# Routing lists of a two-feed-forward transformer block: sixteen tile one-hots by one broadcast comparison, the token number in the row one-hots

## Chip, cores and metric

One core of one Trainium2 chip runs the whole program in one launch. The metric is the device time of an execution in microseconds (us). TensorE (PE), VectorE (DVE), ScalarE (ACT), GpSimd (POOL) and the queue of SyncE (SP) each work through their own instructions in order and meet at semaphores.

## What is computed

The input is 8 batches of 1024 tokens of 256 numbers. A mixture-of-experts layer (16 experts, the best 2 for each token, 1280 places per expert), a causal attention and a second mixture-of-experts layer follow one another, each behind a layer norm and each added to its input:

```python
x = x + 0.5 * ffn(layernorm(x)); x = x + attn(layernorm(x)); x = x + 0.5 * ffn(layernorm(x))
# inside ffn:
logits = xf @ gate_w.T; top_vals, sel = top_k(sigmoid(logits), 2)
ranks = (cumsum(onehot, axis=0) taken at sel) - 1
slot = where(ranks < capacity, sel * capacity + ranks, none)
padded[slot] = x_rep          # the rows that each expert works on
```

For the experts, the kernel needs the inverse of `slot`: for each place the number of the token that sits there. That list is what the change is about.

## The kernel before

Four phases run one after the other: `route_phase` (routing of the first layer), `expert_phase`, `attention_phase` (which also adds up the first layer's result and routes the second layer), and `expert_phase` again. Routing goes by chunks of 1024 tokens, eight in all; a chunk has TPC = 8 tiles of P = 128 tokens, one token per partition, and TOPK = 2 picks per token. The places of all experts form NST = 160 tiles of 128 rows. `dve_place` turns the rank of each pick into a tile number `tilef` (0 to 159) and a row in the tile `lowf` (0 to 127), both 128 partitions x 2 picks x 8 tiles in float32.

The list of a chunk is a matrix product. For tile j and pick k, the stationary operand is a row one-hot (128 tokens x 128 rows) and the moving operand a tile one-hot (128 tokens x 160 tiles) that carries the token number instead of a 1. Sixteen such matmuls (`pe_list`, L536) add up in one PSUM bank to "row x tile -> token number"; `dve_list` (L551 to L555) takes the sum into `slots`.

The one-hots are made on two engines at the same time. `dve_onehots` makes, for each tile j, the row one-hot of pick 0 (L512, 128x128 float16, one comparison with a per-partition number) and both tile one-hots (L515, 128x160 float16, compared with `tilef` and multiplied by the token number: two per-partition numbers). `pool_onehots` makes the eight row one-hots of pick 1 on POOL (L524), once DVE has finished the chain of `dve_place`. PE takes them in the order j, k and waits for each: `onehots` counts L515, `row_onehots` counts L524.

The order around that, written out by hand for each engine:

- In `route_phase`, DVE's step for a chunk c is largest(c), list(c-1), choose(c), statistics of chunk c+2, place(c), onehots(c). PE's is the first gate matmuls of c+1, rank(c), the last gate matmuls of c+1, list(c). POOL's is the norm factors of c+2 (L177 to L184), then its eight row one-hots.
- In `attention_phase`, everything of a batch b stands in `body(b)`, and the routing of b-1 is spread over it. DVE makes place(b-1) and the one-hots of tiles 0 and 1 at the end of `body(b)`, between the low halves of the next q and k (L1545) and the last residual (L1581); tiles 2 to 7 follow in `body(b+1)`, two behind each low half of v (L1553). PE works off the list in step 0 of `body(b+1)`. POOL's order is row one-hots (L524) of b-1, eight gathers of expert rows (L1251), then at the head of `body(b+1)` the norm factors for the routing of batch b (L177 to L184), which ACT needs for the normed rows (L335), which PE turns (L346).
- At the end of `attention_phase` the last two chunks are routed with nothing beside them: onehots(6), list(6), the gate of chunk 7, choose, place, onehots(7), list(7), and `dve_finish` writes the index lists that the last phase gathers by.

Of the kernel before, what the change touches and what calls it, by code (L numbers as in the profile page):

```python
# [19 lines left out]
F16 = mybir.dt.float16  # L20
I32 = mybir.dt.int32
U32 = mybir.dt.uint32
ALU = mybir.AluOpType
# [3 lines left out]
P = 128  # L27
BATCH, SEQ, D = 8, 1024, 256
T = BATCH * SEQ
E, FF, TOPK = 16, 512, 2  # L30
# [3 lines left out]
TPC = SEQ // P  # L34
# [3 lines left out]
NST = E * TPE  # L38
# [11 lines left out]
PICKS = TOPK * TPC  # L50
# [8 lines left out]
def after(eng, sem, n):  # L59

    if not (isinstance(n, int) and n <= 0):
        eng.wait_ge(sem, n)  # L62


def stand_alone(eng, s):


    eng.sem_inc(s.stood_alone, 1)  # L68
# [118 lines left out]
class Router:  # L187
# [9 lines left out]
    def __init__(self, nc, ctx, s, name, source, rows, banks, last_banks=None, picks=False):  # L197
        def sb(n, shape, dt):
            return ctx.enter_context(nc.sbuf_tensor(f"{name}_{n}", shape, dt))

        def sem(n):
            return s.sems.enter_context(nc.semaphore(f"{name}_{n}"))

        self.nc, self.s, self.source, self.banks, self.last_banks = nc, s, source, banks, last_banks
        self.rows, self.picks = rows, picks
        self.CHAIN = 13 if picks else 11
        self.xc = sb("xc", [P, TPC, D], F32)
        self.xn = sb("xn", [P, TPC, D], F32)
        self.xnT = sb("xnT", [P, DC, SEQ], F32)
        self.stats = sb("stats", [P, TPC, 6], F32)  # L210
        self.mv = sb("mv", [P, TPC, 2], F32)
        self.vareps = sb("vareps", [P, TPC], F32)
        self.rstd = sb("rstd", [P, TPC], F32)
        self.shift = sb("shift", [P, TPC], F32)
        self.ex = sb("ex", [P, TPC * E], F32)
        self.ex1 = sb("ex1", [P, TPC * E], F32)
        self.prob = sb("prob", [P, TPC * E], F32)
        self.top = sb("top", [P, TPC, 8], F32)
        self.idx = sb("idx", [P, TPC, 8], U32)
        self.idf = sb("idf", [P, TOPK, TPC], F32)  # L220
        self.sum1 = sb("sum1", [P, TPC], F32)
        self.sum2 = sb("sum2", [P, TPC], F32)
        self.rsum = sb("rsum", [P, TPC], F32)
        self.wt = sb("wt", [P, TOPK, TPC], F32)
        self.oh = sb("oh", [P, TOPK, TPC, E], F32)
        self.chosen = sb("chosen", [P, TPC, E], BF16)
        self.gt = sb("gt", [P, TOPK, TPC, E], F32)
        self.gate = sb("gate", [P, TPC, E], F32)
        self.taken = sb("taken", [P, E], BF16)
        self.rk = sb("rk", [P, TOPK, TPC, E], F32)  # L230
        self.rank = sb("rank", [P, TOPK, TPC], F32)
        self.rank_i = sb("rank_i", [P, TOPK, TPC], I32)
        self.high = sb("high", [P, TOPK, TPC], I32)
        self.low = sb("low", [P, TOPK, TPC], I32)
        self.lowf = sb("lowf", [P, TOPK, TPC], F32)
        self.over = sb("over", [P, TOPK, TPC], F32)
        self.tile1 = sb("tile1", [P, TOPK, TPC], F32)
        self.tilef = sb("tilef", [P, TOPK, TPC], F32)
        self.at_slot = sb("at_slot", [P, TOPK, TPC], F32)
        self.onehot_row = sb("onehot_row", [P, TPC, TOPK, P], F16)  # L240
        self.onehot_tile = sb("onehot_tile", [P, TPC, TOPK, NST], F16)
        self.taken_slot = sb("taken_slot", [P, NST], F32)

        self.x_in = [sem(f"x_in{h}") for h in range(2)]
        self.stat = sem("stat")
        self.meanvar = sem("meanvar")
        self.scaled = sem("scaled")
        self.normed = sem("normed")
        self.xn_out = sem("xn_out")
        self.turned = sem("turned")  # L250
        self.logits = sem("logits")
        self.chain = sem("chain")
        self.chosen_ok = sem("chosen_ok")
        if not picks:
            self.gate_parts = sem("gate_parts")
            self.gate_ok = sem("gate_ok")
            self.gate_out = sem("gate_out")
        self.ranked = sem("ranked")
        self.onehots = sem("onehots")
        self.row_onehots = sem("row_onehots")  # L260
        self.listed = sem("listed")
        self.added = sem("added")
        self.carried = sem("carried")
        self.counted = sem("counted")

        self.read = [sem(f"read{u}") for u in range(7)]
# [238 lines left out]
    def dve_onehots(self, dve, c, tiles=range(TPC)):  # L505


        s = self.s
        if 0 in tiles:
            after(dve, self.listed, c)  # L510
        for j in tiles:
            dve.tensor_scalar(self.onehot_row[:, j, 0, :], s.iota_tile[:, 0:P], self.lowf[:, 0, j:j + 1],  # L512
                              None, ALU.is_equal)
            for k in range(TOPK):
                dve.tensor_scalar(self.onehot_tile[:, j, k, :], s.iota_tile[:], self.tilef[:, k, j:j + 1],  # L515
                                  s.token[:, j:j + 1], ALU.is_equal, ALU.mult).then_inc(self.onehots, 1)

    def pool_onehots(self, pool, c):

        pool.wait_ge(self.chain, c * self.CHAIN + self.CHAIN)  # L520
        after(pool, self.listed, c)
        stand_alone(pool, self.s)
        for j in range(TPC):
            pool.tensor_scalar(self.onehot_row[:, j, 1, :], self.s.iota_tile[:, 0:P],  # L524
                               self.lowf[:, 1, j:j + 1], None, ALU.is_equal).then_inc(self.row_onehots, 1)

    def pe_list(self, pe, c):

        self.wait_bank(pe, 6, c)
        n = TPC * TOPK  # L530
        for i in range(n):
            j, k = i // TOPK, i % TOPK
            pe.wait_ge(self.onehots, c * n + i + 1)
            if k == 1:
                pe.wait_ge(self.row_onehots, c * TPC + j + 1)
            last = pe.matmul(self.bank(6, c)[:, 0:NST], self.onehot_row[:, j, k, :], self.onehot_tile[:, j, k, :],  # L536
                             start=(i == 0), stop=(i == n - 1))
        last.then_inc(self.listed, 1)

# [1155 lines left out]
```

## Time and profile before

| | us |
|---|---|
| runs before, median of 3 | 1757.99 (1754.9 to 1758.72) |
| the profiled execution | 1751.85 |
| its span in the trace | 1750.1 |
| PE busy | 1498.0 (86%) |
| DVE busy | 1148.3 (66%) |
| POOL busy | 929.8 (53%) |
| ACT busy | 694.1 (40%) |
| mean granted TensorE clock | 0.936 of full speed |

All times in the trace are us from the start of the span. The routing phase lies at about 10 to 168 us, the attention phase from about 620 to 1170 us, the two expert phases between and behind. Busy shares over the whole span hide that the phases have different limits, so the change is read from the stretches it lies in. In the timeline a line is: start, length, engine, line of the kernel, operation, output <- inputs, shape, and in brackets the idle time of the engine before it and what ended it; instructions of one kind that follow each other are merged with their count (x8).

### The profile page before, as it was taken

Reading aid. Unit: us, or ns where it says so; the run is one execution under the profiler, and the core shown is the slowest. Engines: PE = TensorE matmul, PEld = TensorE weight load, DVE = VectorE, ACT = ScalarE, POOL = GpSimd, SP = SyncE. Lnnn points to the kernel's source line nnn. Section 1 sums busy time; section 2 is a strip of 40 time slices with the busy share of each in tenths; the row PEclk is TensorE's granted clock in tenths of the full one; section 3 lists DMA queues with packets and bytes.
Section 4 is the critical chain, followed back from the end, with each engine's and each line's share of the span. In section 5 each row is a group of like instructions: output and inputs, shape, how many; then the busy total and the mean of one; then the engine's idle time right before and its main releaser. Section 6 shows DMA issues by size and latency. Waiting matters only on the chain. (4 is left out here: it accounts for less than half of the span.)

```text
span 1750.1 us, 33067 instructions
## 1 busy us (share of the span) xinstructions
PE 1498.0 (86%) x11100; PEld 1403.5 (80%) x11101; DVE 1148.3 (66%) x3084; ACT 694.1 (40%) x1348; POOL 929.8 (53%) x923
## 2 busy tenths in 40 slices
PE   4885999999999908999999999949988978878882
PEld 4663999999999907888888888839987868877882
DVE  4998666666677536688888888666645554545541
ACT  3431433444444314545445455414433333333331
POOL 2444633333344062445643653157787777777776
PEclk9995999999999959999999999969999998899996
DMA  4430644444454152435344432126565555555544
GB/s 157 151 110 31 177 129 122 144 147 120 138 150 131 50 165 88 137 105 167 92 129 123 145 94 85 54 60 153 100 126 101 97 104 114 108 98 101 98 78 55
DMA packets 161858, 198.49 MB, mean 113 GB/s; under 512 B 22752, under 2 KB 138976, under 8 KB 161760
## 3 DMA queue, kind: packets, MB, share of 16 engines
q0 software_dynamic: 44544, 81.04, 23.1%
q1 hardware_dynamic: 117216, 116.16, 20.6%
q8 instruction: 59, 0.97, 0.2%
q14 instruction: 39, 0.32, 0.1%
HBM read 119.69 MB, written 77.46 MB: 113 GB/s over the span
## 5 line engine op out<-in xcount | busy, mean ns | idle before, releaser
L803 POOL DMA_INDIRECT m_xg<-rows,m_gidx x320 | 335.1, 1047 | 287.6 <-ACT m_yo L988 194.8
L938 PE MATMUL psum<-m_w2h,m_hh 128*128 128x256 f32 x1092 | 310.8, 285 | 0.3
L938 PE MATMUL psum<-m_w2l,m_hh 128*128 128x256 f32 x1092 | 308.9, 283 | 0.0
L938 PE MATMUL psum<-m_w2h,m_hl 128*128 128x256 f32 x1092 | 308.7, 283 | 0.0
L814 POOL DMA_INDIRECT out<-m_yo,m_sidx x160 | 268.5, 1678 | 58.5 <-issue 42.7
L1011 DVE TENSOR_TENSOR m_xl<-psum,m_xh 128x512 fp32r<-128x512 f32 x160 | 110.6, 691 | 266.1 <-ACT m_xh L970 265.6
L978 ACT ACTIVATE m_h<-psum 128x512 f32<-128x512 f32 x320 | 189.1, 599 | 226.2 <-PE psum L911 224.2
L911 PE MATMUL psum<-m_xh,m_w1h 128*128 128x256 f32 (+1 forms) x1112 | 244.5, 303 | 0.0
L911 PE MATMUL psum<-m_xl,m_w1h 128*128 128x256 f32 (+1 forms) x1112 | 232.7, 292 | 0.0
L1023 DVE TENSOR_TENSOR m_hl<-m_h,m_hh 128x512 fp32r<-128x512 f32 x320 | 223.8, 699 | 11.0
L911 PE MATMUL psum<-m_xh,m_w1l 128*128 128x256 f32 (+1 forms) x1112 | 230.8, 290 | 0.0
L1021 DVE CAST m_hh<-m_h 128x512 fp32r<-128x512 f32 x320 | 142.9, 447 | 130.9 <-ACT m_h L978 129.8
L938 PEld LDWEIGHTS psum<-m_w2h,m_hh 128*128 128x128 f32 x1092 | 209.4, 192 | 0.7 <-issue 0.2
L938 PEld LDWEIGHTS psum<-m_w2l,m_hh 128*128 128x128 f32 x1092 | 209.5, 192 | 0.0
L938 PEld LDWEIGHTS psum<-m_w2h,m_hl 128*128 128x128 f32 x1092 | 209.4, 192 | 0.0
L1251 POOL DMA_INDIRECT at_yb<-y,pick_slot x128 | 126.1, 985 | 124.7 <-POOLq L755 50.6
L911 PEld LDWEIGHTS psum<-m_xl,m_w1h 128*128 128x128 f32 x1112 | 182.5, 202 | 0.0
L911 PEld LDWEIGHTS psum<-m_xh,m_w1h 128*128 128x128 f32 x1112 | 181.3, 202 | 0.8 <-issue 0.4
L911 PEld LDWEIGHTS psum<-m_xh,m_w1l 128*128 128x128 f32 x1112 | 181.0, 200 | 0.0
L886 PE MATMUL psum<-ident,m_xg 128*128 128x128 f32 x546 | 90.7, 291 | 95.2 <-DMA m_xg<-rows,m_gidx 93.5
L886 PEld LDWEIGHTS psum<-ident,m_xg 128*128 128x128 f32 x546 | 63.6, 146 | 105.6 <-DMA m_xg<-rows,m_gidx 76.7
L970 ACT ACTIVATE m_xh<-psum 128x512 fp32r<-128x512 f32 x160 | 95.4, 596 | 110.7 <-PE psum L886 109.7
(218 smaller groups left out, 3086.2 us busy)
## 6 DMA issues: line engine op xcount, KB each, us to landing
y<-m_yo SPq DMA_DIRECT2D x80, 256.0 KB, 2.2
raw<-w SPq DMA_DIRECT2D x32, 512.0 KB, 5.2
m_raw<-w SPq DMA_DIRECT2D x32, 512.0 KB, 4.9
r_xc<-x SPq DMA_DIRECT2D x16, 512.0 KB, 4.1
rows<-r_xn SPq DMA_DIRECT2D x8, 1024.0 KB, 7.1
at_xa<-x SPq DMA_DIRECT2D x16, 512.0 KB, 4.9
x<-at_xa SPq DMA_DIRECT2D x16, 512.0 KB, 3.1
at_xr<-x SPq DMA_DIRECT2D x16, 512.0 KB, 7.0
```

Source lines behind the costliest of these rows:

```text
L803: pool.indirect_dma_start(xg[b][:, t, :], None, rows[:, :], bass.IndirectOffsetOnAxis(gidx[j // GPE][:, k:k + 1], axis=0),).then_inc(gathe ...
L814: pool.indirect_dma_start(stream[:, :], bass.IndirectOffsetOnAxis(sidx[j // GPE][:, k:k + 1], axis=0), yo[b][:, t, :], None, compute_op=AL ...
L886: last = pe.transpose(px[j % 2][:, k * P:(k + 1) * P], xg[b][:, t, d * P:(d + 1) * P], s.ident[:])
L911: last = pe.matmul(out, a[w][:, d, f * P:(f + 1) * P], b[p][:, d, 0:n_rows], start=(n == 0), stop=(n == 3 * DC - 1))
L938: last = pe.matmul(out, a[p][:, f, t * P:(t + 1) * P], b[w][:, f, :], start=(n == 0), stop=(n == 3 * FC - 1))
L970: act.activation(xh[j % 2][:], px[j % 2].rearrange("p (d t) -> p d t", d=DC), ACT.Copy).then_inc(x_hi, 1)
L978: act.activation(h[p][:, 2 * q:2 * q + 2, :], ph[p][:, q * BANK:(q + 1) * BANK].rearrange("p (f t) -> p f t", f=2), ACT.Gelu).then_inc(act ...
L1011: dve.tensor_tensor(xl[j % 2][:].rearrange("p d t -> p (d t)"), px[j % 2], xh[j % 2][:].bitcast(F32).rearrange("p d t -> p (d t)"), ALU.su ...
L1021: dve.tensor_copy(hh[p][:, rows, :], h[p][:, rows, :]).then_inc(h_hi, 1)
L1023: dve.tensor_tensor(hl[p][:, rows, :], h[p][:, rows, :], hh[p][:, rows, :].bitcast(F32), ALU.subtract).then_inc(h_lo, 1)
L1251: pool.indirect_dma_start(yb[g % NYB][:], None, s.y1[:, :], bass.IndirectOffsetOnAxis(s.pick_slot[:, at:at + 1], axis=0),).then_inc(y_in[g ...
```

## The change

One broadcast `tensor_tensor` comparison on DVE makes all sixteen tile one-hots of a chunk (128x2560) ahead of the rows; it takes no token number. The token number is multiplied into the row one-hots instead, on DVE (pick 0) and on POOL (pick 1), as a second per-partition number. The semaphore `onehots` now counts the eight row one-hots of DVE. The array of tile one-hots has the picks outermost.

```diff
-        self.onehot_tile = sb("onehot_tile", [P, TPC, TOPK, NST], F16)
+        self.onehot_tile = sb("onehot_tile", [P, TOPK, TPC, NST], F16)
@@ dve_onehots
         if 0 in tiles:
             after(dve, self.listed, c)
+            dve.tensor_tensor(self.onehot_tile[:].rearrange("p k j n -> p (k j) n"),
+                              s.iota_tile[:].unsqueeze(1).to_broadcast([P, PICKS, NST]),
+                              self.tilef[:].rearrange("p k j -> p (k j)").unsqueeze(2).to_broadcast([P, PICKS, NST]),
+                              ALU.is_equal)
         for j in tiles:
             dve.tensor_scalar(self.onehot_row[:, j, 0, :], s.iota_tile[:, 0:P], self.lowf[:, 0, j:j + 1],
-                              None, ALU.is_equal)
-            for k in range(TOPK):
-                dve.tensor_scalar(self.onehot_tile[:, j, k, :], s.iota_tile[:], self.tilef[:, k, j:j + 1],
-                                  s.token[:, j:j + 1], ALU.is_equal, ALU.mult).then_inc(self.onehots, 1)
+                              s.token[:, j:j + 1], ALU.is_equal, ALU.mult).then_inc(self.onehots, 1)
@@ pool_onehots
             pool.tensor_scalar(self.onehot_row[:, j, 1, :], self.s.iota_tile[:, 0:P],
-                               self.lowf[:, 1, j:j + 1], None, ALU.is_equal).then_inc(self.row_onehots, 1)
+                               self.lowf[:, 1, j:j + 1], self.s.token[:, j:j + 1],
+                               ALU.is_equal, ALU.mult).then_inc(self.row_onehots, 1)
@@ pe_list
-            pe.wait_ge(self.onehots, c * n + i + 1)
-            if k == 1:
+            if k == 0:
+                pe.wait_ge(self.onehots, c * TPC + j + 1)
+            else:
                 pe.wait_ge(self.row_onehots, c * TPC + j + 1)
-            last = pe.matmul(self.bank(6, c)[:, 0:NST], self.onehot_row[:, j, k, :], self.onehot_tile[:, j, k, :],
+            last = pe.matmul(self.bank(6, c)[:, 0:NST], self.onehot_row[:, j, k, :], self.onehot_tile[:, k, j, :],
```

## Rows read from the trace of the kernel before

**Rows 1.** Windows: start:end, length, PE, PEld, DVE, ACT, POOL busy, clock, DMA.

```profile
92.00:110.00 18.00, 16.53 (x78) 12.86 (x78) 16.89 (x101) 6.87 (x14) 7.31 (x12) 1.00 0.38 117
```

**Rows 2.** Timeline of one routing chunk, 95 to 103 us, two engines.

```profile
95.36 0.24 DVE L512 TENSOR_SCALAR r_onehot_row<-iota_tile,r_lowf 128x128 f16<-128x128 f16 x1
95.47 4.96 POOL L524 TENSOR_SCALAR r_onehot_row<-iota_tile,r_lowf 128x128 f16<-128x128 f16 x8
96.21 0.54 DVE L515 TENSOR_SCALAR r_onehot_tile<-iota_tile,r_tilef,token 128x160 f16<-128x160 f16 x2
96.67 0.24 DVE L512 TENSOR_SCALAR r_onehot_row<-iota_tile,r_lowf 128x128 f16<-128x128 f16 x1
100.42 0.21 DVE L415 TENSOR_SCALAR r_ex<-r_ex 128x128 f32<-128x128 f32 x1
102.52 0.38 DVE L551 TENSOR_SCALAR r_taken_slot<-psum,chunk_at 128x160 f32<-128x160 f32 x1
```

**Rows 3.** Timeline, end of the attention phase: the last two chunks.

```profile
1144.48 5.10 POOL L524 TENSOR_SCALAR at_route_onehot_row<-iota_tile,at_route_lowf 128x128 f16<-128x128 f16 x8 [1.84 <-DVE at_route_tilef L497]
1148.66 1.97 PE L536 MATMUL psum<-at_route_onehot_tile,at_route_onehot_row 128*128 128x160 f16 x16
1161.47 5.05 POOL L524 TENSOR_SCALAR at_route_onehot_row<-iota_tile,at_route_lowf 128x128 f16<-128x128 f16 x8 [2.22 <-DVE at_route_tilef L497]
1166.99 0.38 DVE L551 TENSOR_SCALAR at_route_taken_slot<-psum,chunk_at 128x160 f32<-128x160 f32 x1 [0.63 <-PE psum L536]
```

**Rows 4.** Timeline, routing phase, last chunk but one.

```profile
142.71 0.49 DVE L483 TENSOR_TENSOR r_rk<-r_oh,psum 128x128 f32<-128x128 f32 x2 [1.61 <-PE psum L472]
```

**Rows 5.** POOL and PE in one attention batch, 963 to 983 us.

```profile
963.72 4.70 POOL L524 TENSOR_SCALAR at_route_onehot_row<-iota_tile,at_route_lowf 128x128 f16<-128x128 f16 x8 [6.46 <-DVE at_route_tilef L497]
...
978.56 0.24 POOL L177 TENSOR_SCALAR at_route_vareps<-at_route_mv 128x8 f32<-128x8 f32 x1
982.47 0.79 PE L346 MATMUL psum<-ident,at_route_xn 128*128 128x128 f32 x4 [2.12 <-ACT at_route_xn L335]
```

**Rows 6.** Waits of PE in the attention phase: total us, times, longest.

```profile
PE psum L346 <- ACT at_route_xn L335: 11.2, 6, 2.1
```

**Rows 7.** Groups by line and shape: count, busy us, mean ns.

```profile
L1510 DVE SCALAR_TENSOR_TENSOR at_xa<-at_yb,pick_wt,at_xa 128x256 f32<-128x256 f32 x128 | 57.5, 491 | 22.2 <-DMA at_yb<-y,pick_slot 21.0
L512 DVE TENSOR_SCALAR r_onehot_row<-iota_tile,r_lowf 128x128 f16<-128x128 f16 x64 | 16.0, 250 | 0.0
L440 DVE TENSOR_TENSOR r_oh<-iota_e,r_idf 128x256 f32<-128x256 f32 x8 | 3.3, 416 | 0.0
L1647 DVE TENSOR_TENSOR at_wl<-at_raw_w,at_wh 128x1536 fp32r<-128x1536 f32 x1 | 1.8, 1759 | 0.0
L515 DVE TENSOR_SCALAR r_onehot_tile<-iota_tile,r_tilef,token 128x160 f16<-128x160 f16 x128 | 35.3, 316 | 0.0
L177 POOL TENSOR_SCALAR r_vareps<-r_mv 128x8 f32<-128x8 f32 x8 | 1.9, 240 | 80.9 <-DVE r_mv L321 80.9
```

**Rows 8.** Timeline, 748 to 752 us: a POOL and a DVE instruction of two inputs.

```profile
748.35 2.41 POOL L1241 TENSOR_TENSOR at_xr<-at_xr,at_bv 128x1024 f32<-128x1024 f32 x1
749.87 1.18 DVE L1510 SCALAR_TENSOR_TENSOR at_xa<-at_yb,pick_wt,at_xa 128x256 f32<-128x256 f32 x1
```

**Rows 9.** Timeline, POOL's L450 behind DVE's L444, and alone.

```profile
955.81 0.29 DVE L444 TENSOR_TENSOR at_route_chosen<-at_route_oh 128x128 bf16<-128x128 f32 x1
955.86 0.73 POOL L450 TENSOR_TENSOR at_route_gt<-at_route_oh,at_route_wt 128x256 f32<-128x256 f32 x1 [7.50 <-DVE at_route_oh L440]
...
1141.36 0.62 POOL L450 TENSOR_TENSOR at_route_gt<-at_route_oh,at_route_wt 128x256 f32<-128x256 f32 x1
```

**Rows 10.** DVE and POOL at the one-hots of an attention batch, 780 to 785 us.

```profile
780.49 4.72 POOL L524 TENSOR_SCALAR at_route_onehot_row<-iota_tile,at_route_lowf 128x128 f16<-128x128 f16 x8 [6.46 <-DVE at_route_tilef L497]
783.89 0.25 DVE L512 TENSOR_SCALAR at_route_onehot_row<-iota_tile,at_route_lowf 128x128 f16<-128x128 f16 x1
```

**Rows 11.** Windows, behind PE's stall in one batch: length, PE busy (count), clock, DMA.

```profile
860.50:862.00 1.50, 1.50 (x8) 0.50 0.31 87
```

## The prediction

> **What bounds the kernel now.** I read the windows first, then the timeline of each place where the one-hots are made, the waits of PE, and the groups by line. The change lies in two phases with different limits. In the routing phase DVE is busy 16.89 of 18.00 us [rows 1], so a chunk lasts as long as DVE's instructions. A chunk's one-hots take DVE from 95.36 to 100.42, 5.06 us; POOL makes its eight rows beside that, from 95.47 to 100.43 [rows 2]. DVE comes to the list (L551) only at 102.52, behind 2.10 us of other work. L551 can start 0.47 us after POOL's last row: in the last chunk of the attention phase the rows end at 1161.47 + 5.05 = 1166.52, and L551 starts at 1166.99 [rows 3]. So POOL's rows are early by 102.52 - 100.43 - 0.47 = 1.62 us. At one of the eight chunks DVE waits for PE's rank (1.61 us, [rows 4]), which stands behind the previous list on PE: there the end of the list counts, not DVE.
>
> In the attention phase PE is the bound but for one stall. POOL runs rows, then eight gathers, then the norm factors (963.72, 978.56) without a pause worth naming, and PE stands 2.12 us for the normed rows that come from these factors [rows 5]. The waits of PE have this stall six times, 11.2 us in all, of which five have the full 2.1 [rows 6]. What is added to POOL between the end of DVE's `tilef` and the factors is added to the time of these five batches.
>
> **DVE's part.** Per chunk the change removes 16 of L515, adds one comparison of 2560 columns, and adds a second per-partition number to 8 of L512. Two of L515 take from 96.21 to 96.67 [rows 2], so 0.23 us from start to start, although each lasts 0.316 us [rows 7]: neighbours overlap by 0.08 us. L512 takes 5.06/8 - 0.46 = 0.17. With the second number a row lies between 0.17 and L515's 0.23; I take 0.23, the row with the same two numbers: 8 x 0.23 = 1.85 us. For the comparison the nearest row is L440, the same broadcast form at 256 columns, 0.416 us; two-input DVE instructions grow to 1.759 us at 1536 columns, 1.05 ns a column [rows 7], so 2560 columns give 1.759 + 1.07 = 2.83 us. No row shows a two-input comparison into float16 from a mixed pair, so below that stands half the columns' time, 1.49 us; above, nothing in the rows is dearer. DVE's new block is 2.83 - 0.08 + 1.85 = 4.60 us, a gain of 0.46 us per chunk.
>
> That sum hangs on start-to-start times. The Trainium skill ("VectorE: DVE Perf Modes", "The TRN2 errata") gives SBUF work as 58 cycles plus the columns over the speed-up, at 0.96 GHz; by it 8 rows and 16 tile one-hots at four columns a cycle are an estimate of 2.4 us, the new block 3.5, and DVE would lose 1.1 us per chunk. The measured 5.06 us decides against that.
>
> **POOL's part, and what I expect to decide.** The new comparison has two inputs in SBUF, and POOL's rows read SBUF at the same time. Two places show what that does. L1241 on POOL (two inputs) ends at 750.76; DVE's L1510, also of two inputs, starts at 749.87 and lasts 1.18 us instead of its mean 0.491 [rows 7, 8]: it ends 0.29 us after POOL lets go. The other way round, POOL's L450 beside DVE's L444 lasts 0.73 instead of 0.62 and ends 0.49 us after L444 [rows 9]. So I hold that POOL's rows stand while the comparison runs. The short L515 hardly hold them: a row is 0.62 us beside them [rows 2] and 4.70/8 = 0.59 without [rows 5].
>
> Order in a routing chunk: DVE starts at 95.36, POOL's first row at 95.47, so DVE is first. POOL's row 1 then ends 0.47 us behind the comparison (0.49, less 0.02 for its shorter instruction), seven more follow at 0.60: 2.83 + 0.47 + 4.20 = 7.50 us after DVE's start. The second number on a POOL row has no row. Below stands nothing, above 0.59 - 0.24 = 0.35 us, all that a row of 128 columns and one such number costs over L177, which has 8 columns and none [rows 5, 7]. I take what L515 costs over L512, 0.316 - 0.250 = 0.066 us, nearer to nothing, because it is the only price of a second number that the trace has; 0.53 us per chunk. So POOL ends 8.03 us after DVE's start instead of 5.07: +2.96 us.
>
> The sum:
> - Routing phase. L551 can start 8.03 + 0.47 = 8.50 us after the block's start instead of 7.16: +1.34 us, at six of the seven passages from chunk to chunk, 8.0 us; DVE then stands for PE's list, and what is queued behind, choosing, statistics and placing, is late with it, POOL's norm factors too. At the passage where PE's rank binds, and at the last chunk, the whole 2.96 counts, 5.9 us. Together +14.0.
> - Attention phase, five batches. POOL's rows start at 780.49, the comparison at 783.89 [rows 10], so six rows are done and two stand behind it. They end at 783.89 + 2.83 + 0.47 + 0.59 = 787.78 instead of 780.49 + 4.70 = 785.19, +2.59, with the second numbers +3.12. Eight gathers and the factors are late by that, ACT's normed rows, and PE's stall grows from 2.1 to 5.2 us: 5 x 3.12 = +15.6.
> - There DVE makes tiles 0 and 1 in 2.83 + 0.38 us instead of 2 x 0.63, so the last residual, the statistics and the first low half of v are 1.9 us late, and PE and the stores on SP's queue with them. I cost this at nothing, for PE stands 2.1 us later in the same batch anyway, and DVE gets 3 x 0.8 us back from the six tiles that follow. Without that cover it is up to 1.9 us in each of six batches.
> - End of the attention phase. Of chunk 6 PE's list ends at 1148.66 + 1.97 = 1150.63 [rows 3]; POOL's rows would end at 1144.28 + 8.03 = 1152.31 (DVE starts 0.2 us ahead of POOL there) and the list 0.43 later: +2.1. Of chunk 7 POOL ends at 1161.27 + 8.03 = 1169.30 instead of 1166.52: +2.8. Together +4.9.
>
> Sum +34.5 us on the profiled execution's 1751.85, so 1786.3. The median of the runs lies 6.1 us above that execution; on it the forecast is **1792 us**. Not counted: behind PE's stall the granted clock stood at 0.50, the 1.2 GHz level, for a whole window of 1.50 us [rows 11]; a longer stall may cost 0.75 us more per batch, up to 4 us. With POOL's second number free the sum is 34.5 - 15 x 0.53 = 26.6 (15 blocks: eight chunks, five batches, two at the end); at 0.35 us a row it is 26.6 + 15 x 2.8 = 69.
>
> **Rivals.**
> *POOL is not held back* (not slower). The mechanism is at the start of the comparison: it decides if POOL's rows keep their 0.59 to 0.62 us beside it. For it: they do so beside L515. Against it: both directions of [rows 8, 9]. Then POOL's path costs 0.53 us per block at most, in places where it binds (5 batches, 2 chunks and the end: 4.2 us), and DVE gains 6 x 0.46 = 2.8: 1757.99 + 1.4, and with the second number free 1755. The Trainium skill ("SBUF — State Buffer", "Who interferes with whom") says that a DVE instruction with two SBUF inputs and a POOL instruction that reads SBUF exclude each other for the whole instruction; the rows just named agree, for POOL as for DVE.
>
> *The comparison runs at two columns a cycle*: 1.49 us. For it: output and one input are float16. Against it: L444 with a 16-bit output lasts 0.29 us at 128 columns [rows 9], no less than the line through L440 gives (0.28). POOL would end 1.34 us earlier: nothing left at the six passages, 2 x 1.6, 5 x 1.8, 2 at the end: +14, 1772.
>
> *POOL's rows go first and the comparison waits for all eight.* For it: POOL's instructions stand close behind one another. Against it: L512 and L515 get in between them now. DVE's block would be 5.6 + 2.7 + 1.85 = 10.1 us, +5 at each of eight chunks and at the last two, +3 spread over the attention: +53, 1811.
>
> **How the numbers follow.** The forecast 0.68, POOL not held back 0.17, two columns a cycle 0.06, POOL first 0.05, what I have not seen 0.04. A measurement tells about 0.2% (3.5 us) from no change. POOL not held back splits between no change (0.09) and faster (0.08, where the second number is free or two columns a cycle hold too); of the unseen 0.02 are faster and 0.01 no change. So faster 0.10, same 0.10, slower 0.80. The range takes the forecast with the second number from free (1784) to 0.2 us a row (+16, 1808) and the clock (+4), and reaches down to the case of two columns: 1766 to 1813.
>
> **What would show it.** Right: the comparison at 2.8 us, the first of POOL's rows lasting 3 us in a routing chunk and one in the middle in an attention batch, the others about 0.65; DVE idle before L551 for PE in each routing chunk, a chunk 1.3 us longer; PE's wait at L346 near 5 us. Wrong: POOL's rows of equal length throughout, no wait before L551, PE's wait still at 2.1; or the comparison at 1.5 us, or starting only behind POOL's rows.

## The result and the profile after

The changed kernel takes 1822.42 us (median of 4 runs, 1816.84 to 1829.09) against 1757.36 us (4 runs) of the kernel before beside it: a ratio of 1.0373, 95% interval 1.0336 to 1.0411. It is slower by 65 us, and outside the forecast range of 1766 to 1813. The profiled execution took 1821.23 us, its span 1818.8 us against 1750.1; that is 68.7 us, for the profiled execution of the kernel before lies 5.5 us below its median.

Where the 68.7 us of the two spans lie is read from three marks in POOL's timeline: the first copy of gather indices of each expert phase, and the first gather of expert rows of the attention phase.

| us | before | after | difference |
|---|---|---|---|
| routing phase ends | 168.81 | 192.11 | +23.3 |
| first expert phase | 447.77 | 448.10 | +0.3 |
| attention phase | 553.55 | 593.86 | +40.3 |
| of it: to the first row one-hots | 163.91 | 165.54 | +1.6 |
| of it: five batches, start of rows to start of rows | 305.84 | 335.04 | +29.2 |
| of it: from the last batch's rows to the end | 83.80 | 93.28 | +9.5 |
| second expert phase | 579.97 | 584.73 | +4.8 |

The second expert phase runs the same instructions in every kernel here and took 579.3 to 586.9 us in the ten profiles of this study, and 581.4 us of these in experiment 6, which makes its one-hots as the kernel before does. I take the 4.8 us as its spread, not as an effect; no run was made to show it.

First the new instructions, one line each; the three numbers are shortest, median and longest in ns.

```profile
L511 DVE TENSOR_TENSOR r_onehot_tile<-iota_tile,r_tilef x8: 2818/2818/2819, 42.5 to 179.4; 128x2560 f16<-128x2560 f16 x8
...
L525 POOL TENSOR_SCALAR r_onehot_row<-iota_tile,r_lowf,token x64: 788/793/3515, 45.4 to 187.8; 128x128 f16<-128x128 f16 x64
L525 POOL TENSOR_SCALAR at_route_onehot_row<-iota_tile,at_route_lowf,token x64: 788/804/3432, 805.8 to 1229.7; 128x128 f16<-128x128 f16 x64
```

The comparison lasts 2.82 us, as forecast (up to 2.90 in the attention phase). A row on POOL is 0.79 us, not the forecast 0.66, and the longest, held one is 3.5 us. One routing chunk of the changed kernel, DVE then POOL, beside [rows 2]:

```profile
102.79 2.82 DVE L511 TENSOR_TENSOR r_onehot_tile<-iota_tile,r_tilef 128x2560 f16<-128x2560 f16 x1
105.53 1.86 DVE L516 TENSOR_SCALAR r_onehot_row<-iota_tile,r_lowf,token 128x128 f16<-128x128 f16 x8
107.31 0.21 DVE L415 TENSOR_SCALAR r_ex<-r_ex 128x128 f32<-128x128 f32 x1
...
112.56 0.38 DVE L554 TENSOR_SCALAR r_taken_slot<-psum,chunk_at 128x160 f32<-128x160 f32 x1 [3.18 <-PE psum L539]
...
102.98 9.09 POOL L525 TENSOR_SCALAR r_onehot_row<-iota_tile,r_lowf,token 128x128 f16<-128x128 f16 x8
```

DVE's block is shorter, 102.79 to 107.31, 4.52 us instead of 5.06. POOL's eight rows take 9.09 us instead of 4.96, end at 112.07, and DVE stands 3.18 us for the list that needs them: a gain on DVE and a larger loss on POOL, which now ends the chunk. From chunk to chunk it is 20.0 us instead of 17.4. The waits over the whole span (total us, times, longest), of which L346 answers to [rows 6]:

```profile
PE psum L346 <- ACT at_route_xn L335: 28.5, 6, 5.6
DVE r_taken_slot L554 <- PE psum L539: 27.3, 8, 5.0
```

An attention batch, POOL, then PE, beside [rows 5]:

```profile
935.94 8.55 POOL L525 TENSOR_SCALAR at_route_onehot_row<-iota_tile,at_route_lowf,token 128x128 f16<-128x128 f16 x8 [6.50 <-DVE at_route_tilef L497]
...
954.84 0.26 POOL L177 TENSOR_SCALAR at_route_vareps<-at_route_mv 128x8 f32<-128x8 f32 x1
...
958.77 1.12 PE L346 MATMUL psum<-ident,at_route_xn 128*128 128x128 f32 x4 [5.64 <-ACT at_route_xn L335]
```

From the start of the rows to the norm factors it is 18.90 us instead of 14.84; PE's stall is 5.64 instead of 2.12. Two of the five batches grew by about 4.1 us. Three grew by 7.0, and two things set these three apart. One is the granted clock behind the stall. These are the first 6 us from PE's start at L346 in a batch of 65.1 us, then in one of 68.3 us (columns as in [rows 1]; the clock is the third number from the end):

```profile
893.71:899.71 6.00, 6.00 (x35) 5.54 (x36) 5.09 (x13) 4.67 (x12) 4.47 (x6) 0.77 0.42 124
958.77:964.77 6.00, 6.00 (x23) 5.32 (x24) 4.04 (x10) 4.27 (x11) 4.47 (x6) 0.50 0.42 126
```

In the two shorter batches the clock is back at the 2.4 GHz level within these 6 us (means 0.73 and 0.77); in the three long ones it stays at the 1.2 GHz level throughout (0.50), and PE gets through 23 matmuls instead of 35. The other thing the prediction did not see. It stands 8 us later in the long batches (DVE, then PE, then POOL):

```profile
966.27 4.41 DVE L1513 SCALAR_TENSOR_TENSOR at_xa<-at_yb,pick_wt,at_xa 128x256 f32<-128x256 f32 x4
970.61 0.68 DVE L1568 TENSOR_TENSOR at_pTl<-psum,at_pTh 128x512 fp32r<-128x512 f32 x1
...
971.34 0.33 PE L1363 MATMUL psum<-ident,at_prob 128*128 128x128 f32 x1 [0.91 <-DVE at_pTl L1568]
976.81 0.85 PE L1363 MATMUL psum<-ident,at_prob 128*128 128x128 f32 x6 [0.70 <-DVE at_pTl L1568]
...
967.98 2.41 POOL L1244 TENSOR_TENSOR at_xr<-at_xr,at_bv 128x1024 f32<-128x1024 f32 x1
...
980.78 0.24 POOL L177 TENSOR_SCALAR at_vareps<-at_mv 128x8 f32<-128x8 f32 x1 [10.39 <-DVE at_mv L1532]
```

Four combinations of expert rows (L1513, two inputs in SBUF) take 4.41 us, against 4 x 0.48. POOL's addition of the value bias (L1244, two inputs as well) ends at 970.39, and DVE ends 0.29 us after it: the same hold as in [rows 8], but with a held instruction of up to 3.1 us where before had 1.2 at most. What stands behind it on DVE (L1568) is what PE waits for, 0.91 and then 0.70 us; in the batch around 893.71 PE has neither wait.

At the end of the attention phase, POOL's rows of chunk 6 keep PE from its gate matmuls. The timeline of the changed kernel, DVE and PE, then that of the kernel before for the same 16 matmuls:

```profile
1208.83 0.38 DVE L554 TENSOR_SCALAR at_route_taken_slot<-psum,chunk_at 128x160 f32<-128x160 f32 x1 [4.96 <-PE psum L539]
...
1209.44 3.52 PE L375 MATMUL psum<-gw,at_route_xnT 128*128 128x64 f32 x16
```

```profile
1150.90 1.96 PE L375 MATMUL psum<-gw,at_route_xnT 128*128 128x64 f32 x16
```

The windows of these two stretches, changed kernel first:

```profile
1209.44:1212.96 3.52, 3.51 (x17) 3.32 (x16) 0.39 (x3) 0.60 (x1) 0.00 (x0) 0.50 0.02 5
```

```profile
1150.90:1152.86 1.96, 1.96 (x18) 1.82 (x16) 0.77 (x4) 0.60 (x1) 0.00 (x0) 1.00 0.50 167
```

Before the change the 16 list matmuls ran one behind the other in 1.97 us [rows 3], and the clock, 0.50 from 1143 to 1150 us, stood at 1.00 behind them, from 1150.2 to 1156.9. In the changed kernel PE stood 0.33 us for POOL before each of the last pairs, the clock stayed at 0.50, and the 16 gate matmuls took 3.52 us instead of 1.96.

### The profile page after: what moved, and what is told of

Same layout as the page of the kernel before. It is cut to its first block and busy times, and to the rows that moved or that the text cites. A ratio compares the mean times of both kernels' runs of the same rounds, so it can differ in the third digit from the quotient of the medians.

```text
span 1818.8 us, 32659 instructions
## 1 busy us (share of the span) xinstructions
PE 1507.3 (83%) x11100; PEld 1413.3 (78%) x11101; DVE 1144.5 (63%) x2844; ACT 693.1 (38%) x1348; POOL 999.9 (55%) x923
## 3 DMA queue, kind: packets, MB, share of 16 engines
q0 software_dynamic: 44544, 81.04, 22.1%
## 5 line engine op out<-in xcount | busy, mean ns | idle before, releaser
L806 POOL DMA_INDIRECT m_xg<-rows,m_gidx x320 | 341.3, 1067 | 287.3 <-ACT m_yo L991 194.4
L817 POOL DMA_INDIRECT out<-m_yo,m_sidx x160 | 267.0, 1669 | 58.5 <-issue 41.4
```

The source lines that it names most:

```text
L806: pool.indirect_dma_start(xg[b][:, t, :], None, rows[:, :], bass.IndirectOffsetOnAxis(gidx[j // GPE][:, k:k + 1], axis=0),).then_inc(gathe ...
L817: pool.indirect_dma_start(stream[:, :], bass.IndirectOffsetOnAxis(sidx[j // GPE][:, k:k + 1], axis=0), yo[b][:, t, :], None, compute_op=AL ...
```

## The experiments

The theory: POOL loses, in two ways that add up, by a second number on each of its rows and by one row that stands while the comparison reads two inputs from SBUF; all else follows from where POOL's queue is waited for. Rivals: the loss is DVE's (the comparison delays the work behind it), or the clock's. Lengths of phases below are from the marks of the table above. The runs stand in two groups; the kernel before had a median of 1754.27 us beside the first four and of 1755.4 us beside the others.

**1. The second number without the comparison.** Sixteen small tile one-hots on DVE as before, but without the token number; the rows carry it as in the changed kernel.

```diff
-            dve.tensor_tensor(self.onehot_tile[:].rearrange("p k j n -> p (k j) n"),
-                              s.iota_tile[:].unsqueeze(1).to_broadcast([P, PICKS, NST]),
-                              self.tilef[:].rearrange("p k j -> p (k j)").unsqueeze(2).to_broadcast([P, PICKS, NST]),
-                              ALU.is_equal)
         for j in tiles:
+            for k in range(TOPK):
+                dve.tensor_scalar(self.onehot_tile[:, k, j, :], s.iota_tile[:], self.tilef[:, k, j:j + 1],
+                                  None, ALU.is_equal)
             dve.tensor_scalar(self.onehot_row[:, j, 0, :], s.iota_tile[:, 0:P], self.lowf[:, 0, j:j + 1],
```

> The token number moves into the row one-hots as in the change, but the sixteen tile one-hots stay small instructions (one comparison each, no broadcast comparison). Theory, that the change has two prices on POOL, the hold by the two-input comparison and 0.20 us for the second number of each row: POOL's rows last 0.79 us each and none is held; the routing phase keeps about its length (first index copy at 168.8 before, 170 here), attention batches go from 61.3 to about 62.9 us, the total is about +12 us on the kernel before. Rival, that the long POOL rows come from the comparison alone: rows of 0.60 us and the time of the kernel before or a little less.

Measured: 1777.39 us, 1.0134 [1.0103, 1.0166]. Routing ended at 174.56 (+5.8), the attention phase took 569.01 (+15.5). Its rows on POOL (shortest, median, longest):

```profile
L524 POOL TENSOR_SCALAR r_onehot_row<-iota_tile,r_lowf,token x64: 784/880/1006, 42.5 to 170.2; 128x128 f16<-128x128 f16 x64
L524 POOL TENSOR_SCALAR at_route_onehot_row<-iota_tile,at_route_lowf,token x64: 784/799/1006, 787.6 to 1187.4; 128x128 f16<-128x128 f16 x64
```

No row is held, so the hold comes with the comparison. The second number alone costs 0.20 us a row (0.80 against 0.60 in the attention phase), 0.24 beside DVE's small comparisons in the routing phase (0.88 against 0.64), and 23 us of the kernel. That is about a third of the loss. It was more than I had expected: the batches grew by 1.5 to 3.6 us each for 1.6 us more on POOL. For the rest the trace has a likely cause. Here are the first 6 us from PE's start at L346 in the first two batches:

```profile
808.17:814.17 6.00, 6.00 (x23) 5.32 (x24) 4.05 (x10) 4.26 (x11) 4.58 (x5) 0.50 0.38 111
872.41:878.41 6.00, 6.00 (x35) 5.47 (x35) 5.05 (x13) 4.43 (x12) 4.48 (x6) 0.73 0.40 122
```

The batch with 0.50 grew by 3.6 us, that with 0.73 by 1.7. In the other three the mean clock is 0.58, 0.77 and 0.59, and they grew by 2.5, 1.5 and 2.4. No run changed the clock alone, so this is an agreement and not shown.

**2. The comparison without the second number on POOL.** POOL's rows are as before; the token number of pick 1 goes to eight small tile one-hots in an array of their own. DVE therefore has eight instructions more than in the changed kernel. The new array and PE's operand for pick 1 are left out of the excerpt.

```diff
-                              s.token[:, j:j + 1], ALU.is_equal, ALU.mult).then_inc(self.onehots, 1)
+                              s.token[:, j:j + 1], ALU.is_equal, ALU.mult)
+            dve.tensor_scalar(self.onehot_tile1[:, j, :], s.iota_tile[:], self.tilef[:, 1, j:j + 1],
+                              s.token[:, j:j + 1], ALU.is_equal, ALU.mult).then_inc(self.onehots, 1)
@@ pool_onehots
-                               self.lowf[:, 1, j:j + 1], self.s.token[:, j:j + 1],
-                               ALU.is_equal, ALU.mult).then_inc(self.row_onehots, 1)
+                               self.lowf[:, 1, j:j + 1], None, ALU.is_equal).then_inc(self.row_onehots, 1)
```

> The broadcast comparison of 2560 columns is made, but POOL's rows keep one number: the token number is carried in DVE's rows for pick 0 and in eight small tile one-hots on DVE for pick 1 (so the second half of the comparison is made and not read). Theory: POOL's rows last 0.60 us but one that is held, of about 3.3 us; an attention batch goes from 61.3 to about 63.9 us, the routing chunk from 17.4 to 18.8 (here DVE's longer block of 6.4 us counts), in all about +30 us on the kernel before. Rival, that the second number is the whole cost: batches of 61.3 us and no long row.

Measured: 1797.29 us, 1.0244 [1.0213, 1.0275]; routing ended at 184.48 (+15.7), attention 579.48 (+25.9).

```profile
L528 POOL TENSOR_SCALAR r_onehot_row<-iota_tile,r_lowf x64: 595/598/3180, 45.1 to 180.3; 128x128 f16<-128x128 f16 x64
```

Rows cost 0.598 us again, and one is still held, up to 3.18 us: the hold needs no second number. In the attention phase the two parts alone, +15.5 and +25.9, make 41.4 against the 40.3 of both together. That they agree so well is in part chance, for the whole has a second collision (experiment 4) that neither half has: in the five batches of the halves the combinations of expert rows last 0.49 and 0.52 us at most, and none is held. This kernel is not a clean half either, for its DVE block is longer, which counts in the routing phase above all. It was expected at about +30 us and came out at +43.

**3. One input of the comparison in PSUM.** In the routing phase alone, `tilef` lies in a bank of PSUM that is free there, so the comparison reads one input from SBUF. The attention phase is left as changed.

```diff
-        self.tilef = sb("tilef", [P, TOPK, TPC], F32)
+        if picks:
+            self.tilef = s.psum[:, 7 * BANK:7 * BANK + PICKS].rearrange("p (k j) -> p k j", k=TOPK)
+        else:
+            self.tilef = sb("tilef", [P, TOPK, TPC], F32)
```

> The changed kernel, but in the routing phase alone the tile numbers lie in a free PSUM bank, so that the broadcast comparison has one SBUF input instead of two. Theory, that two SBUF inputs hold POOL: no held row in the routing phase, POOL's eight rows in 6.4 us instead of 9.1, a chunk of 17.1 to 17.4 us instead of 20.0, the phase ends at about 171 us instead of 192; the attention phase stays as in the changed kernel; in all about -21 us on it. Rival, that any long DVE instruction holds POOL, or that POOL is slow for another reason: a chunk of 20.0 us and no change.

Measured: 1795.35 us, 1.0232 [1.0202, 1.0262], 27 us less than the changed kernel. Routing ended at 169.64 instead of 192.11, 0.8 us later than before the change; these 22.5 us are the effect, and the rest is no larger than the difference of the second expert phases (579.3 against 584.7). POOL's rows over the routing phase (shortest, median, longest in ns), then the timeline of one chunk (DVE, POOL):

```profile
L528 POOL TENSOR_SCALAR r_onehot_row<-iota_tile,r_lowf,token x64: 784/791/857, 42.7 to 165.3; 128x128 f16<-128x128 f16 x64
```

```profile
94.40 2.81 DVE L514 TENSOR_TENSOR r_onehot_tile<-iota_tile,psum 128x2560 f16<-128x2560 f16 x1
97.13 2.19 DVE L519 TENSOR_SCALAR r_onehot_row<-iota_tile,r_lowf,token 128x128 f16<-128x128 f16 x8
...
94.52 6.30 POOL L528 TENSOR_SCALAR r_onehot_row<-iota_tile,r_lowf,token 128x128 f16<-128x128 f16 x8
```

The comparison is as long as ever, 2.81 us, and DVE's rows behind it are no shorter (2.19 us); no row is held, the longest is 0.857 us. That decides for the hold as the cause and against the comparison's own length. The Trainium skill ("SBUF — State Buffer", "Who interferes with whom") says that a DVE instruction with at most one SBUF input, outside of its two-port modes, does not contend with GpSimd, and that one with two SBUF inputs does with a GpSimd instruction that reads SBUF. The longest row, 0.86 us here and 3.5 us in the changed kernel, agrees with both halves.

**4. The second collision taken away.** POOL adds the value bias to one column of 256 only; in the other columns the bias is left out.

```diff
-                    pool.tensor_tensor(xr[:, rows, :], xr[:, rows, :],
-                                       bv[:].unsqueeze(1).to_broadcast([P, HALF, D]),
+                    pool.tensor_tensor(xr[:, rows, 0:1], xr[:, rows, 0:1],
+                                       bv[:, 0:1].unsqueeze(1).to_broadcast([P, HALF, 1]),
```

> The changed kernel, but POOL's addition of the value bias in the attention phase is made on one column of 256 (the bias is left out of the others), so that it lasts some 0.2 us instead of 2.4. Theory, that in the last three full batches a DVE combination of two SBUF inputs stands behind this addition: the combination of four instructions that lasted 4.4 us lasts 1.8, these batches go from 68.3 to about 65.2 us, the total by -9 us on the changed kernel. Rival, that the 3 us come from the lower granted clock behind the longer stall of PE: the batches stay at 68.

Measured: 1807.14 us, 1.0298 [1.0267, 1.0328]. The attention phase took 585.09, 8.8 us less than in the changed kernel. The combinations of the two (this kernel, then the changed one):

```profile
L1513 DVE SCALAR_TENSOR_TENSOR at_xa<-at_yb,pick_wt,at_xa x128: 466/480/541, 647.9 to 1102.7; 128x256 f32<-128x256 f32 x128
```

```profile
L1513 DVE SCALAR_TENSOR_TENSOR at_xa<-at_yb,pick_wt,at_xa x128: 466/479/3108, 648.5 to 1112.1; 128x256 f32<-128x256 f32 x128
```

The five batches sum to 328.1 us, 7.0 less; the three long ones went from 68.3 to 65.1, 66.6 and 65.8, the two others stayed within 0.3. PE's wait at L346 is unchanged, 28.4 us, so this is a separate thing from POOL's late factors. The whole is 15 us below the changed kernel, but 5 of that lie in the second expert phase, which the edit does not touch.

Not all of the gain is the hold, for the clock behind PE's stall changed with it. In two of the three formerly long batches (columns as above):

```profile
957.56:963.56 6.00, 6.00 (x35) 5.52 (x36) 5.09 (x13) 4.62 (x12) 4.46 (x6) 0.76 0.42 124
1022.66:1028.66 6.00, 6.00 (x23) 5.32 (x24) 4.05 (x10) 4.26 (x11) 4.48 (x6) 0.50 0.41 127
```

Where the clock is at 0.50 as in the changed kernel, the batch is 1.7 us shorter, 66.6 instead of 68.3. In the changed kernel PE waited 0.88 and 0.70 us for L1568 in that batch, and here it does not wait. Where the mean clock is 0.76 the batch is 3.2 us shorter, and in the third, with 0.64, 2.5. So the hold costs about 1.7 us in each of three batches, some 5 us in all, and the rest of the extra 2.9 us goes with the clock. Whether the clock fell less because the hold was gone, this run does not show.

**5. The gathers ahead of the rows in the changed kernel.** POOL stood 6.5 us for `tilef` ahead of its rows in each batch; now it issues its eight gathers there.

```diff
                     if routed(b):
                         r.pool_gates(pool, b - 1)
-                        r.pool_onehots(pool, b - 1)
                     if b < end - 1:
                         gather_y(b + 2, 0)
+                    if routed(b):
+                        r.pool_onehots(pool, b - 1)
```

> The changed kernel, but in each attention batch POOL issues its eight gathers of expert rows ahead of its row one-hots, in the 6.5 us in which it stood for tilef. Theory (what the attention phase lost went through POOL's order rows, gathers, norm factors): the factors come about 6.6 us earlier than in the changed kernel, PE's wait at L346 shrinks from 28.5 us to under 5, the five batches fall from 65 to 68 us to 60 to 62, the attention phase from 593.9 to about 568 us (558 to 575), the median from 1822 to about 1796. Rival (the batches are longer because DVE's comparison makes DVE late, POOL's queue does not matter): the attention phase stays above 585 us. Second rival (the clock: PE loses by the stretches at 0.50 that follow from any stall of DVE): somewhere between, 575 to 585, with the wait at L346 gone.

Measured: 1785.49 us, 1.0178 [1.0160, 1.0197]; the attention phase took 560.77 instead of 593.86, three pairs of starts of rows lay 60.5 to 60.7 us apart, one 63.8 (the last one can't be compared, for no gathers stand ahead of its rows). In one batch:

```profile
928.08 0.95 POOL L1254 DMA_INDIRECT at_yb<-y,pick_slot  x1 [0.30 <-issue]
929.08 8.74 POOL L525 TENSOR_SCALAR at_route_onehot_row<-iota_tile,at_route_lowf,token 128x128 f16<-128x128 f16 x8
937.90 0.26 POOL L177 TENSOR_SCALAR at_route_vareps<-at_route_mv 128x8 f32<-128x8 f32 x1
...
942.37 0.60 PE L346 MATMUL psum<-ident,at_route_xn 128*128 128x128 f32 x4
```

The rows are as long as before this edit (8.74 us, one held), DVE's comparison as well, and PE no longer stands at L346. So the loss of the batches came through POOL's queue, and what DVE's lateness did apart from it is small: 7.2 us are left against the kernel before, and the end of the phase, still +9.5 us, accounts for them. The clock's part went with the stall: from 810 to 1150 us the granted clock is 1.00.

**6. The same exchange in the kernel before.** The edit is that of experiment 5.

> The kernel before with the same exchange, gathers ahead of the row one-hots in each attention batch. If the 2.1 us that PE stands at L346 in five batches come from POOL's queue, as the prediction held, that wait goes from 11.2 us to about 1 and the attention phase from 553.6 to about 541 us: 1742 (1736 to 1748), faster than both kernels. If something else is late right behind the norm factors, the wait moves and the time stays within 4 us of the kernel before.

Measured: 1755.35 us, ratio 0.9997 [0.9984, 1.0010]: nothing. The wait at L346 is gone from the list, the batch around 800 us took 60.0, but two others 64.9 and 63.4. In the first of these (DVE, PE, POOL):

```profile
868.30 3.64 DVE L1511 SCALAR_TENSOR_TENSOR at_xa<-at_yb,pick_wt,at_xa 128x256 f32<-128x256 f32 x2 [3.20 <-DMA at_yb<-y,pick_slot]
...
872.60 0.48 PE L1361 MATMUL psum<-ident,at_prob 128*128 128x128 f32 x1 [5.80 <-DVE at_pTl L1566]
...
869.30 2.35 POOL L1241 TENSOR_TENSOR at_xr<-at_xr,at_bv 128x1024 f32<-128x1024 f32 x1
```

DVE now comes to the combinations earlier than their gathers, waits 3.20 us for them, and then stands behind the bias for the rest of 3.64 us; PE waits 5.80 us for the next product. The wait moved, and the hold with it. With the exchange in both kernels their attention phases differ by 2.2 us (560.77 and 558.53). My expectation of 1742 fell; the alternative in it, the same time within 4 us, held.

**7. Both repairs together**, experiments 3 and 5, no other edit.

> The changed kernel with both repairs: in the routing phase tilef lies in PSUM (no hold of POOL by the comparison), in the attention phase the gathers go first. Theory: the routing phase ends at about 169.6 (as with tilef in PSUM alone), the attention phase takes about 568: 1769 (1759 to 1776), so what is left against the kernel before is the end of the attention phase (+9.5) and DVE's lateness. If the losses of the two phases do not add up, it is over 1780.

Measured: 1765.75 us, 1.0060 [1.0045, 1.0076]. Routing ended at 169.57, the attention phase took 560.57: each repair brings what it brought alone. The repaired change still does not beat the kernel before.

**8. A second operation with a constant.** Experiment 2, but POOL's rows are multiplied by 1.0 (the edit is shown against experiment 2).

```diff
-                               self.lowf[:, 1, j:j + 1], None, ALU.is_equal).then_inc(self.row_onehots, 1)
+                               self.lowf[:, 1, j:j + 1], 1.0,
+                               ALU.is_equal, ALU.mult).then_inc(self.row_onehots, 1)
```

> As the kernel with the comparison alone, but POOL's row one-hots have a second operation with a constant (times 1.0) in place of the token number. Only the length of one undisturbed row on POOL counts: it is 0.598 us with one number and 0.788 with the second per-partition number. If it is 0.60, the second pointer makes the price; if it is 0.75 to 0.79, the second operation does; between, both.

Measured, one run (1802.12 us), of which only the length of a row is used:

```profile
L528 POOL TENSOR_SCALAR at_route_onehot_row<-iota_tile,at_route_lowf x64: 708/724/3378, 800.6 to 1215.2; 128x128 f16<-128x128 f16 x64
```

By the shortest rows it is 0.595 us with one operation (experiment 2), 0.708 with a second one by a constant, 0.788 with the second one by a number per partition (the changed kernel): the operation costs 0.11 us and the number per partition 0.08.

## Why the prediction was wrong

- **DVE's part** held: comparison 2.82 us (forecast 2.83), block 4.52 (4.60). Nothing came of the gain, because POOL's rows now end the chunk.
- **POOL held by the comparison** held: one row of 3 us and more in each chunk but the first, where POOL started behind the comparison; experiments 2 and 3 show it. The held row of the chunk shown above ended at 106.36, 0.75 us behind the comparison (105.61) instead of 0.47. In experiment 2, with rows of one number, it was 0.48 (84.27 against 83.79), so the 0.47 was right for such a row, and the difference belongs to the second number.
- **The second number on a POOL row, taken as 0.066 us, is the step that failed.** It measured 0.20 (0.80 against 0.60, the medians of the attention phase), inside the bounds 0 to 0.35 but far from the value chosen. That value came from DVE, the only price in the trace; experiment 8 shows that on POOL an added operation and an added number per partition each cost more than that. At 0.20 a block grows by 8 x 0.134 = 1.07 us: the routing phase's +14.0 becomes 14.0 + 8 x 1.07 = 22.6 (measured 23.3), the five batches' +15.6 becomes 20.9 (29.2), the end's +4.9 becomes 7.0 (9.5). The sum of 34.5 becomes 50.6, 1808.6 us on the median: the upper part of the range, and 14 us short of the measured 1822. So this term is the larger part of the miss, and what the sum left out took the time out of the range.
- **What was missing from the sum** is a second hold: POOL, 4 us late, puts its bias beside DVE's combinations in three of five batches. With the clock these batches are 3 x 2.9 = 8.7 us longer than POOL's lateness makes them; the hold is some 5 us of that by experiment 4. Why it spared the first two batches was not traced. The prediction had the row that shows this very hold, [rows 8], and used it only for the new pair of instructions.
- **The clock**, left out of the sum and given up to 4 us in the range, showed at two places: the remaining 3.6 us or so of those 8.7 (an estimate, 8.7 less 3 x 1.7), and 1.56 us for 16 gate matmuls at the end of the phase. Of the 9.5 us there, 3.8 are the last chunk (1221.57 to 1234.07 against 1161.47 to 1170.13) and 5.1 the one before it (22.1 us instead of 17.0), these 1.56 among them.
- **DVE's lateness in attention, counted at nothing**, is consistent with experiment 5: with POOL's queue out of the way three of the four batches that can be compared are as short as before (60.5 to 60.7 us), comparison and all. The fourth, 63.8 us, was not traced.
- The remaining 1.6 us at the start of the attention phase and 5.1 of the expert phases were not traced; the latter is within the spread of the second expert phase.
- **The rivals**: rows on POOL were not of equal length, the comparison was not 1.49 us, and POOL's rows did not all go first. Each fell by the row that the prediction had named for it.

## What to carry to other kernels

Folding many short instructions of one engine into a long one is priced on the neighbours too: ask which other engine stands while the long form runs, and whether an operand can come from PSUM instead, which here gave back 22 of the 23 us that one phase had lost. A price of one engine (a second number for 0.07 us on DVE, 0.20 on POOL) is no price on another; where only such a price exists, keep the whole range and look at how many times the term is counted, here 120. When an engine that stands in a queue gets later, list the pairs of instructions that will newly meet, not only the waits that grow. And when a repair makes a batch shorter, look at the granted clock in it before the whole gain is put down to the repair.

## What the runs showed that I had not expected

- On POOL a row of 128 float16 columns costs 0.60 us with one operation, 0.71 with a second by a constant, 0.79 with a second by a number per partition.
- POOL's rows last 0.79 us alone and 0.88 beside DVE's short comparisons of one SBUF tensor (experiment 1): these slow it a little, where the two-input comparison holds a row for up to 3.5 us.
- Taking a stall of 2.1 us in each of five batches away from the kernel before brought nothing (ratio 0.9997): in the batch that was looked at, DVE, now early, met late gathers and the bias.
